# Edge sums of the last stream are placed in node rows by transfers through two tables

### What is the reference?

```python
x = x + _L0_gnn_ref(_layernorm(x), ...)       # messages over the edges
x = x + _L0_ffn_ref(_layernorm(x)[None], ...)[0]   # half of the rows
# third layer: attention over the edges, 8 heads of 32
h = (xn @ W).reshape(N, HEADS, HEAD_DIM)
a_src = jnp.einsum('nhd,hd->nh', h, att_src)
a_dst = jnp.einsum('nhd,hd->nh', h, att_dst)
e = jax.nn.leaky_relu(a_src[src] + a_dst[dst], NEG_SLOPE)
ee = jnp.exp(e - emax[dst])
denom = jax.ops.segment_sum(ee, dst, num_segments=N)
agg = jax.ops.segment_sum(h[src] * (ee / denom[dst])[:, :, None], dst, num_segments=N)
out = layer_norm(agg.reshape(N, 256) + xn @ W_res + bias, ln2_g, ln2_b)
x = x + out + gelu_tanh(out @ ffn_w1 + ffn_b1) @ ffn_w2 + ffn_b2
# fourth layer: 8 experts of three 256x256 products for every row, weighted by a softmax
x = x + _L1_ffn_ref(_layernorm(x)[None], ...)[0]
```

### What was edited?

In the last stream the shift products, the low part of the window sums and the fetches of shift matrices go. A window's sums are copied to SBUF in one fp32 piece, and SyncE stores its four quarters, 32 rows each, at the row of the quarter's head, in turn into two tables in memory (`part0`, `part1`) that begin as zeros; a window's stores are issued when those of the window before have landed. For each tile SyncE reads 128 rows from either table, and VectorE adds the two and then adds them to the node's own terms. The preparation writes the zeros, once all of x is in, and has more conditions on the spread of the targets, under which the fast way is taken. The first stream no longer stores its shift matrices. The plans are made anew from the changed steps and costs.

```diff
@@ -240,6 +243,11 @@
     sp.dma_start(b.WW[:, :, :], A["L1_gnn_W"].rearrange("(k p) n -> p k n", p=P)).then_inc(S.w_in, 16)
     sp.dma_start(b.ATC[:, :, :], A["attc"]).then_inc(S.w_in, 16)
     sp.dma_start(b.HM[:, :, :], A["headmask"]).then_inc(S.w_in, 16)
+    sp.wait_ge(S.zeros, 1)
+    sp.wait_ge(c.x_in[6], 16)
+    for part in c.part:
+        sp.dma_start(part.rearrange("(p k) n -> p k n", p=P), b.ZERO[:, :].unsqueeze(1).to_broadcast(
+            [P, (NP + P) // P, 264])).then_inc(S.zero_out, 16)
...
@@ -396,14 +406,19 @@
                     heads.unsqueeze(2).to_broadcast([P, NW, 3, 4]), ALU.subtract)
 
     v.tensor_tensor(b.DQ[:, :], b.BQ[:, 1:4 * NW + 1], b.BQ[:, 0:4 * NW], ALU.subtract)
+    v.tensor_tensor(b.D2[:, :, :], heads[:, 0:NW - 1, 2:4], heads[:, 0:NW - 1, 0:2], ALU.subtract)
     own.done(v.tensor_tensor(b.DV[:, :], heads[:, :, 0], b.WB[:, :], ALU.subtract))
     own.done(v.scalar_tensor_tensor(out=b.DV[:, :], in0=b.DV[:, :], scalar=-1.0, in1=b.DV[:, :], op0=ALU.mult, op1=ALU.max))
-    v.tensor_scalar(b.DQ[:, :], b.DQ[:, :], float(Q - 1) + 0.5, None, ALU.is_gt)
+    v.tensor_scalar(b.D1[:, :], b.DQ[:, 0:4 * NW - 3], 0.5, None, ALU.is_lt)
+    v.tensor_scalar(b.D2[:, :, :], b.D2[:, :, :], float(Q) - 0.5, None, ALU.is_lt)
     own.done(v.tensor_scalar(b.DV[:, :], b.DV[:, :], float(DEV) + 0.5, None, ALU.is_gt))
+    own.done(v.tensor_scalar(b.DQ[:, :], b.DQ[:, :], float(Q - 1) + 0.5, None, ALU.is_gt))
     v.tensor_reduce(b.FL[:, 0:1], b.DV[:, :], AX.X, ALU.max)
-    own.done(v.tensor_reduce(b.FL[:, 1:2], b.DQ[:, :], AX.X, ALU.max))
-    own.done(v.tensor_tensor(b.FL[:, 0:1], b.FL[:, 0:1], b.FL[:, 1:2], ALU.max))
-    own.done(v.tensor_copy(c.FLAG[0:1, 0:1], b.FL[0:1, 0:1]))
+    v.tensor_reduce(b.FL[:, 1:2], b.D1[:, :], AX.X, ALU.max)
+    v.tensor_reduce(b.FL[:, 2:3], b.D2[:, :, :].rearrange("p w u -> p (w u)"), AX.X, ALU.max)
+    own.done(v.tensor_reduce(b.FL[:, 3:4], b.DQ[:, :], AX.X, ALU.max))
+    own.done(v.tensor_reduce(b.FL[:, 4:5], b.FL[:, 0:4], AX.X, ALU.max))
+    own.done(v.tensor_copy(c.FLAG[0:1, 0:1], b.FL[0:1, 4:5]))
...
@@ -1044,15 +1058,7 @@
             for i in (2 * u, 2 * u + 1):
                 if i < len(pieces):
                     fetch(i)
-        elif step == "shift_out":
-            t, = x
-            n = len(TW[t])
-            on.wait_ge(S.shift, t + 1)
-            sp.dma_start(c.osd[t][:, 0:P * n], b.OS[:, 0:n, :].rearrange("p a n -> p (a n)")).then_inc(S.shift_out, 16)
     on.wait_ge(S.piece_out, 32 * NPIECE)
-    if not fast:
-        return
-    on.wait_ge(S.shift_out, 16 * NT)
...
 def first_pool(nc, c, b, S):
@@ -1221,7 +1227,6 @@
             t, = x
             if t:
                 on.wait_ge(S.tile_mm, t)
-                on.wait_ge(S.shift_out, 16 * t)
             tile_shifts(v, c, b, t).then_inc(S.shift, 1)
...
 
+def quarters_of(w):
+    return 4 if w < NW - 1 else 2
+
+
+def placed_upto(w):
+
+    return 16 * sum(quarters_of(i) for i in range(w + 1))
+
+
+def sum_in(S, t):
+    return (S.sum_in0, S.sum_in1)[t % 2]
...
-        late = waiting[:1]
-        for t in late:
-            put(("tile", t), 1.3)
-            if t + 1 < NT:
-                put(("shift", t + 1), 0.0)
+        for t in coming:
+            put(("add", t), 1.0)
+        coming = waiting[:1]
+        for t in coming:
+            put(("fetch_sums", t), 0.0)
         del waiting[:1]
+        if i + 1 < NJ:
+            put(("factors", i + 1), 0.0)
         if i:
-            put(("sum", i - 1), 1.2)
+            put(("sum", i - 1), 1.8)
             if i % 3 == 0 or i == NJ:
                 w = (i - 1) // 3
                 put(("evac", w), 0.3)
-                done_window = [w]
+                put(("place", w), 0.0)
                 waiting.extend(ready_after(w))
-        for t in late:
-            put(("add", t), 0.6)
-        if i + 1 < NJ:
-            put(("factors", i + 1), 0.6)
-        for w in done_window:
-            put(("evac_lo", w), 0.5)
-        done_window = []
-    for t in waiting:
-        put(("tile", t), 1.3)
-        if t + 1 < NT:
-            put(("shift", t + 1), 0.0)
-        put(("add", t), 0.6)
+    for t in coming:
+        put(("add", t), 1.0)
+    for n, t in enumerate(waiting):
+        if n == 0:
+            put(("fetch_sums", t), 0.0)
+        if n + 1 < len(waiting):
+            put(("fetch_sums", waiting[n + 1]), 0.0)
+        put(("add", t), 1.0)
...
         add("PE", tok, 0.14, [("rowhot", i), ("window", i // 3)], lag=DRAIN, bank=1, frees=("weight", i))
     elif step == "sum":
         j, = x
-        add("PE", tok, 0.74, [("onehot", j), ("weigh", j), j % 3 == 0 and j >= 3 and ("evac_lo", j // 3 - 1)], lag=DRAIN)
+        add("PE", tok, 0.74, [("onehot", j), ("weigh", j), j % 3 == 0 and j >= 3 and ("evac", j // 3 - 1)], lag=DRAIN)
     elif step == "evac":
         w, = x
-        add("ACT", tok, 0.35, [("sum", last_unit(w)), w >= RV and ("tile", tiles_of(w - RV)[1])])
-    elif step == "evac_lo":
-        add("DVE", tok, 0.36, [("evac", x[0])])
-    elif step == "shift":
+        add("ACT", tok, 0.35, [("sum", last_unit(w)), w >= RV and ("place", w - RV)])
+    elif step == "place":
+        w, = x
+        add("SP", tok, 2.3, [("evac", w), w and ("place", w - 1)], lag=2.4)
+    elif step == "fetch_sums":
         t, = x
-        add("SP", tok, 0.45, [t and ("tile", t - 1)], lag=4.0)
-    elif step == "tile":
-        t, = x
-        add("PE", tok, 0.25 * len(TW[t]), [("evac_lo", TW[t][-1]), ("shift", t)], lag=DRAIN, bank=1, frees=("add", t))
+        add("SP", tok, 0.9, [("place", TW[t][-1]), t >= 2 and ("add", t - 2)], lag=4.5)
     elif step == "add":
         t, = x
-        add("DVE", tok, 0.42, [("tile", t), ("self", t)])
+        add("DVE", tok, 0.95, [("fetch_sums", t), ("self", t)])
...
@@ -2329,8 +2343,8 @@
     b.OT = sb("OT", [3 * Q, 2, 512], BF16)
     b.ROW = sb("ROW", [3 * Q, RO, 512], BF16)
     b.NDW = sb("NDW", [3 * Q, RN, 4, 16], BF16)
-    b.WIN = [sb("WIN2h", [P, RV, 264], F32R), sb("WIN2l", [P, RV, 264], F32R)]
-    b.OS = sb("OS2", [P, 4, P], F32R)
+    b.WIN = sb("WIN2", [P, RV, 264])
+    b.SUMS = [sb("SUMa", [P, 2, 264]), sb("SUMb", [P, 2, 264])]
...
                 row_in(S, j), 16)
-        elif step == "shift":
+        elif step == "place":
+            w, = x
+            if w % 2 == 0:
+                heads = nc.values_load_multi_w_load_instructions(
+                    c.HEAD[0:1, 4 * w:4 * w + 8], engines=[mybir.EngineType.SP], min_val=0, max_val=N - 1,
+                    skip_runtime_bounds_check_because="a node's number")[1]
+            on.wait_ge(S.evac, w + 1)
+            if w:
+                on.wait_ge(S.placed, placed_upto(w - 1))
+            for u in range(quarters_of(w)):
+                sp.dma_start(c.part[u % 2][bass.ds(heads[4 * (w % 2) + u], Q), :], b.WIN[Q * u:Q * u + Q, w % RV, :]).then_inc(
+                    S.placed, 16)
+        elif step == "fetch_sums":
             t, = x
-            n = len(TW[t])
-            if t:
-                on.wait_ge(S.tile_mm, t)
-            sp.dma_start(b.OS[:, 0:n, :].rearrange("p a n -> p (a n)").bitcast(F32), c.osd[t][:, 0:P * n]).then_inc(S.shift, 16)
+            on.wait_ge(S.placed, placed_upto(TW[t][-1]))
+            if t >= 2:
+                on.wait_ge(S.sums, t - 1)
+            for i in range(2):
+                sp.dma_start(b.SUMS[i][:, t % 2, :], c.part[i][P * t:P * t + P, :]).then_inc(sum_in(S, t), 16)
...
         if i in free:
@@ -2589,27 +2615,12 @@
             on.wait_ge(S.rowhot, i + 1)
             if i:
                 on.wait_ge(S.factor, i)
-            if tiles_done:
-                on.wait_ge(S.sums, tiles_done)
             w = i // 3
             on.wait_ge(nd_in(S, w % RN), 64 * (w // RN + 1))
             for u in range(4):
                 ins = pe.matmul(PB[1][:, 16 * u:16 * u + 16], b.OT[:, i % 2, P * u:P * u + P], b.NDW[:, w % RN, u, :],
                                 start=True, stop=True)
             ins.then_inc(S.nd_mm, 1)
-            factors = i + 1
-        elif step == "tile":
-            t, = x
-            on.wait_ge(S.shift, 16 * (t + 1))
-            on.wait_ge(S.evac, TW[t][-1] + 1)
-            on.wait_ge(S.factor, factors)
-            if t:
-                on.wait_ge(S.sums, t)
-            for i, w in enumerate(TW[t]):
-                pe.matmul(PB[1][:, 0:264], b.OS[:, i, :], b.WIN[0][:, w % RV, :], start=(i == 0), stop=False)
-                ins = pe.matmul(PB[1][:, 0:264], b.OS[:, i, :], b.WIN[1][:, w % RV, :], start=False, stop=(w == TW[t][-1]))
-            ins.then_inc(S.tile_mm, 1)
-            tiles_done = t + 1
...
@@ -2733,8 +2744,8 @@
             w, = x
             on.wait_ge(S.edge_mm, min(3 * w + 3, NJ))
             if w >= RV:
-                on.wait_ge(S.tile_mm, tiles_of(w - RV)[1] + 1)
-            a.copy(b.WIN[0][:, w % RV, :], PB[2][:, 0:264]).then_inc(S.win_hi, 1)
+                on.wait_ge(S.placed, placed_upto(w - RV))
```

(41 more changed lines are left out.)

### What does the profiler show before the change?

The page is one execution under the profiler, slowest core; times in us unless marked ns, Lnnn a source line. Parts: engine busy times, 40 slices in busy tenths (PEclk is TensorE's granted clock), DMA queues, the critical chain, the costliest instruction groups (busy, mean ns, idle before and its releaser), DMA issues.

```text
span 2904.1 us, 49593 instructions
## 1 busy us (share of the span) xinstructions
PE 2334.9 (80%) x17049; PEld 1910.1 (66%) x17049; DVE 1918.1 (66%) x5104; ACT 1318.6 (45%) x2734; POOL 1795.4 (62%) x1695
## 2 busy tenths in 40 slices
PE   8346677777766768575379899999999999999998
PEld 7324455555554547475157778878878888788887
DVE  9624445444444446665577798897988888977754
ACT  6102233333333325243035565656656655656665
POOL 0377777777777773363777777676775767754000
PEclk9977788888888878687579999999999999999999
DMA  3554444544554442057668787786876877866434
GB/s 112 157 155 134 138 146 138 148 146 135 149 148 135 147 138 64 22 169 215 199 197 261 242 278 208 236 250 197 252 233 208 246 220 220 265 204 195 147 131 132
DMA packets 287448, 516.66 MB, mean 178 GB/s; under 512 B 85454, under 2 KB 180817, under 8 KB 287189
## 3 DMA queue, kind: packets, MB, share of 16 engines
q1 hardware_dynamic: 208613, 297.79, 31.9%
q0 software_dynamic: 75264, 212.04, 26.3%
q10 hardware_dynamic: 3312, 3.55, 0.4%
HBM read 451.42 MB, written 61.78 MB: 177 GB/s over the span
## 4 chain that ended last, share of the span: by engine, by line
PE 39%; POOL 7%; issue 3%; DVE 2%; DMA 1%; ACT 0%; SPq 0%; POOLq 0%; DVEq 0%
PE PB L117 33%; POOL G L2555 7%; PE PB L2584 3%; DMA ROW<-relrow 1%; DMA G<-tab,SRCL 1%; PE PB L2597 1%; PE PB L2609 0%; PE PB L2610 0%; DVE H2l L3070 0%; PE PB L2620 0%; PE PB L2651 0%; PE PB L2665 0%; DVE G L2896 0%; PE PB L2663 0%; PE PB L2686 0%
## 5 line engine op out<-in xcount | busy, mean ns | idle before, releaser
L2555 POOL DMA_INDIRECT G<-tab,SRCL x784 | 937.9, 1196 | 393.4 <-issue 242.1
L1065 POOL DMA_INDIRECT G<-tab,SRCL x784 | 758.9, 968 | 261.1 <-issue 242.8
L2812 ACT ACTIVATE TFm<-PB,BIA,SCL 128x512 f32<-128x512 f32 (+2 forms) x416 | 313.2, 753 | 374.3 <-PE PB L117 360.6
L1103 PE MATMUL PB<-G,OR 128*32 128x257 f32 x1568 | 155.2, 472 | 338.0 <-issue 313.9
L1103 PEld LDWEIGHTS PB<-G,OR 128*32 128x32 f32 x1568 | 38.1, 118 | 400.5 <-issue 395.7
L117 PE MATMUL PB<-MW,H2h 128*128 128x256 f32 x1568 | 288.3, 283 | 5.0 <-DVE H2l L3070 5.0
L117 PE MATMUL PB<-YTMh,MW 128*128 128x512 f32 (+2 forms) x832 | 287.1, 395 | 0.1
L117 PE MATMUL PB<-H1h,MW 128*128 128x512 f32 (+2 forms) x832 | 285.4, 395 | 0.3 <-DVE H1l L3070 0.3
L907 DVE TENSOR_TENSOR OR<-iotaf,REL 128x128 f32<-128x128 f32 x392 | 108.9, 286 | 234.3 <-PE PB L1103 188.8
L117 PEld LDWEIGHTS PB<-MW,H2h 128*128 128x128 f32 x1568 | 242.2, 188 | 15.0 <-issue 7.9
L2896 DVE TENSOR_TENSOR G<-G 128x1024 f32<-128x1024 f32 x196 | 238.5, 1217 | 0.7
(11 more groups left out here) (343 smaller groups left out, 6551.3 us busy)
## 6 DMA issues: line engine op xcount, KB each, us to landing
MW<-msplit SPq DMA_DIRECT2D x312, 512.0 KB, 4.1
G<-tab,SRCL POOLq DMA_INDIRECT x1568
ROW<-relrow SPq DMA_DIRECT2D x196, 96.0 KB
msplit<-FWs SPq DMA_DIRECT2D x68, 256.0 KB, 2.9
tab<-ACC SPq DMA_DIRECT2D x7, 896.0 KB, 7.4
resd<-RSG SPq DMA_DIRECT2D x49, 128.0 KB, 2.6
AR<-tab SPq DMA_DIRECT2D x49, 128.0 KB, 4.1
RI<-resd SPq DMA_DIRECT2D x49, 128.0 KB, 4.4
```

The lines of the kernel that those rows point to most:

```text
L1065: po.indirect_dma_start(b.G[:, s % RU, q, 0:256], None, c.tab0, bass.IndirectOffsetOnAxis(ap=c.SRCL[:, 2 * s + q:2 * s + q + 1].bitcast(U3 ...
L1103: ins = pe.matmul(PB[w % 2][Q * q:Q * q + Q, 0:257], b.OR[:, u % RH, q, :], b.G[:, (2 * u + q // 2) % RU, q % 2, :], start=first, stop=last)
L2555: po.indirect_dma_start(b.G[:, j % RP, u, :], None, c.tab1, bass.IndirectOffsetOnAxis(ap=c.SRCL[:, 4 * j + u:4 * j + u + 1].bitcast(U32), ...
L2812: a.activation(b.TM[:, m, 0:n], PB[of][:, 0:n], ACT.Relu, bias=b.BIA[:, l, q:q + 1], scale=b.SCL[:, l, q:q + 1]).then_inc(S.h2_relu if l e ...
```

### How fast was the old version?

| | |
|---|---|
| time, median of 3 | 2910.44 us (2908.67 to 2914.28) |
| profiled execution, its own time | 2907.46 us |
| its span | 2904.1 us |
| TensorE busy | 2334.9 us (80%) |
| VectorE busy | 1918.1 us (66%) |
| ScalarE busy | 1318.6 us (45%) |
| GpSimd busy | 1795.4 us (62%) |
| moved by DMA | 516.66 MB, mean 178 GB/s |

### What did the forecast say?

The prediction took TensorE as the limit of the last stage: 32 us from removed products, less 5 for the start and 2 for the preparation, gives 25 us, 2910 to 2885 us, with a range of 2860 to 2908 us.

### Faster or slower?

Change in run time: -0.65%.

The changed kernel takes 2890.55 us (2884.63 to 2894.88), the kernel before 2909.84 us in the executions beside it: a ratio of 0.9935, 95% interval 0.9924 to 0.9946, that is 19 us less (16 to 22). The profiled execution took 2894.76 us, its span is 2892.9 us; it is one of the longer ones of its kernel, so the two traces are only 11 us apart.

The account below looks back on a forecast made before the run.

Parts of the forecast that it names:

- The price of the products: Last stage, TensorE: 324 shift products removed at 0.12 us between starts, about 39 us, of which 32 us count.
- The start: Start of the last stage: first tile's sums go through memory, a write then a read, before node work; 5 us lost.
- The preparation: Preparation: 13.5 MB of zeros written before the table stores, mostly hidden, plus a few small VectorE steps; 2 us lost.
- the first stream: First stream: loses its 49 stores, which no engine there waited long for; counted as nothing.
- VectorE: Last stage: loses 66 subtractions, 28 us, gets 49 additions, about 20 us; not the limit, so counted as nothing.
- The strongest way to the other side: SyncE's 262 more stores and landing waits delay edge rows and expert weights, starving TensorE; about 2940 us; slower given 0.11.

### Why was the prediction right, and what it owed to chance?

The forecast was 2885 us, 25 less than before; the measured time is 2890.6 us, 19 less (16 to 22). The main cause is shown: the last stream had TensorE as its limit, and 324 shift products left it. With 318 useless products of the same size put back into the changed kernel, in the same order and beside the same transfers, it took 2919.8 us in place of 2890.6, that is 30 us more (25 to 35). The measured gain of 19 us is those 30 less 11 us, by which that same kernel, with about the work of the kernel before on TensorE, was slower than the kernel before. The 30 us hold for this order, which was not planned for these products; taken out of the old order, products were worth half as much each. So it is shown that the removed products make the kernel faster, and how the 19 us divide holds for one order only.

**The price of the products (forecast 39 us, of which 32 would count).** The forecast took 324 products at the 0.12 us between two starts and let a part widen gaps. (Six of them with the gap behind them fill 0.82 us, 0.137 us each, which would be 44 us.) In the new order the step held at the size that it discounted: 0.094 us each. But this is no constant. With all but 49 of the products taken out of the kernel before, in its own order, 275 fewer brought 15 us, 0.055 us each. Up to about 1600 us the edges keep the pace of GpSimd's gathers (172 of 220 us busy between 1380 and 1600 us in either kernel, nearly all the rest pauses of 0.3 us between two gathers), so that a product removed there mostly leaves a gap. The two traces agree: TensorE was busy for 27.7 us less in the last stream, and 16.5 us of it became idle time, 10.8 us before 1600 us and 5.7 behind. Its waits for VectorE's factors and weighed edges went from 59.3 to 84.8 us. Why a product is worth 0.094 us in one order and 0.055 in the other is not shown; with only the products behind 1600 us counted, the old order should have given 27 us and not 15.

**The start (forecast 5 us).** The first group of output rows was stored 13 us later than before, which looks like this cost, but no run shows that the late start costs anything at the end. The kernel before, replanned from one other cost, stored its first group 9 us later and was 15 us faster. And the reason was only half right. I held the round trip through memory itself responsible, and left out that the engines run in an order planned ahead for that round trip. Without stores and fetches, in the same order, the first store was still 9 us late, and the time of 2886.7 us can't be told from the changed kernel's. The same kernel without transfers, planned as if they took no time, stored its first rows 14 us earlier, at 1591.7 us (one profiled execution of each), but took 2896.8 us: this start was lost again further on. Planned with the two landing times (2.4 and 4.5 us) at zero, the complete kernel took 2941.5 us, and VectorE stood 85.2 us for sums on their way, against 4.8 us. TensorE had the same work in the last stream there, busy for 1452.6 us against 1449.3. So in this kernel the latency is either allowed for in the plan, or paid as waits.

The Trainium skill (DMA: Bandwidth & Descriptors, Anatomy of one DMA) gives a transfer that GpSimd issues a fixed cost of about 2 us, most of it the receipt that its last byte has landed. The stores here are issued by SyncE. SyncE waited 1.0 us on average and 2.8 us at the longest for the stores of a window, 25 times, before it could issue the fetch; these waits begin only when it comes to the fetch, so they are of that size without measuring it.

**The preparation (forecast 2 us).** Nothing. The 13.5 MB of zeros were sent from 26 us on; the table stores behind them began at 99.13 us against 99.11, the first gather at 125.22 us against 125.14, and the first gather of the last stream at 1358.2 us against 1358.5. So the first stream, forecast at nothing, gave nothing either.

**VectorE (forecast nothing).** Its busy time is the same, 1913.9 against 1918.1 us. What its changed steps cost isn't separated from the 11 us.

**The strongest way to the other side (SyncE's 262 stores hold back edge rows and weights, 2940 us).** It didn't come. SyncE waited 510.8 us for free weight buffers, against 640.9 before: it has time left. Fetches that didn't wait for any landing left the kernel at 2890.2 us. The 2941.5 us of the kernel planned without landing times are not this path, near as the number is: there VectorE stood for the sums, and for edge rows only 27.6 us against 21.1.

**The clock.** The granted clock between 1380 and 1600 us fell from 0.76 to 0.71, and once the result was known I took this for the reason of the late start. That is not borne out: with 384 useless products in the gaps it rose to 0.89, the first store came 8 us later still, and the kernel took 2893.4 us. What these products cost and what the clock gave are not measured apart. The Trainium skill (TensorE: Matmul & The Clock Gate, Loop structure matters more than you think) advises to keep the products dense so that the clock stays up. The trace agrees that the clock rose with the density (TensorE busy for 170 of 220 us in place of 133), but the kernel was not faster with it: GpSimd started 156 gathers there in place of 157, and they set the pace of the edges.

**What stays open.** The 11 us are the sum of the new order, the transfers (2 us, known to within 7) and VectorE's other steps, and they can't be divided further here. Not tried was the changed kernel with the products put back and its order planned for them. The kernel before took 2897.0 us, 15 us less, when one planned cost was changed from 0.42 to 0.45 and nothing else. The order alone moves this kernel by nearly as much as the whole change; against that plan of the kernel before the change is worth about 4 us (ratios of 0.9935 and 0.9949), which their intervals don't tell from nothing. A forecast of 25 us was near 19 because the products are worth 30 us in this order, and because the new order happened to lose no more than 11. Another plan of the same transfers and arithmetic lost 49 us more. My sum held nothing for the order, so that it came this near is partly luck.

### What carries over to other kernels?

Where each engine's order is planned ahead from estimated costs, any change of a step or a cost reshuffles the whole stream; measure how much the order alone is worth (replan with one cost a little off) before a difference of half a per cent is put down to the change. Price removed work by taking it out of the old order and by putting it back as useless work in the new one, and not by its spacing: here the two gave 0.055 and 0.094 us for a product. Moving work from a full engine to the DMA queues can pay if the plan is told the true landing times: here the same transfers cost 2 us, known to within 7, with the landing times in the plan, and the kernel took 49 us more with them left out of it.

### What did the hardware show that I had not expected?

- Three kernels with the same arithmetic and the same transfers on the changed path differ only by order or by useless products: 2890.6 us, 2893.4 us with 384 more products at the start, 2941.5 us with the planned landing times at zero. Nearly 400 products in the gaps of a stretch that keeps the gathers' pace cost less than the intervals resolve (a ratio of 0.9937 against 0.9935).
- With those products the granted clock of 220 us rose from 0.71 to 0.89, and the kernel was not faster for it.
- GpSimd's gathers of the start follow one another with pauses of 0.3 us, about 157 of them in 220 us, whatever TensorE does beside them: 156 to 159 in every kernel shown here for that stretch.
- 13.5 MB of stores beside the preparation (mean 319 GB/s over the first 60 us) did not delay the table stores (99.13 us against 99.11).
